# Leaving out semaphore waits that other waits cover, and clearing a gate buffer later, in a mixture-of-experts convolution on eight cores

**Trace summary.** One profiled execution on the slowest core, in us unless ns is written; L12 is line 12 of the kernel. 1 busy time (PEld: TensorE's weight loads), 2 busy tenths in 40 slices (PEclk: granted clock), 3 DMA queues, 4 the chain that ended last, 5 costly groups with the idle time before them and its releaser, 6 DMA issues.

```text
span 393.9 us, 7617 instructions; the slowest of 8 cores (380.4 to 393.9 us)
## 1 busy us (share of the span) xinstructions
PE 356.2 (90%) x1231; PEld 216.8 (55%) x1231; DVE 334.6 (85%) x496; ACT 264.1 (67%) x431; POOL 239.2 (61%) x310
## 2 busy tenths in 40 slices
PE   4898899999989998999797999999799999879982
PEld 3355566665556665466464566565466666455550
DVE  6245999998899997898697999898688899989893
ACT  1456587876757776777665777676667777657761
POOL 6032346774756766757654767666566677677753
PEclk9799999999999999999999999999989999989998
DMA  7975665898789998979567988888989765357564
GB/s 185 316 247 82 130 182 161 237 220 221 160 265 250 224 204 239 219 204 246 192 188 215 240 207 253 245 178 252 216 183 229 209 217 162 116 164 213 173 209 165
DMA packets 46598, 80.91 MB, mean 205 GB/s; under 512 B 6472, under 2 KB 8648, under 8 KB 46552
## 3 DMA queue, kind: packets, MB, share of 16 engines
q1 hardware_dynamic: 46264, 79.90, 75.8%
q10 hardware_dynamic: 288, 0.52, 0.4%
HBM read 53.79 MB, written 26.62 MB: 204 GB/s over the span
## 4 chain that ended last, share of the span: by engine, by line
PE 41%; DMA 31%; issue 11%; DVE 8%; ACT 5%; SPq 2%; DVEq 1%; POOL 0%; ACTq 0%; POOLq 0%
DMA gates<-gates_dram 23%; PE ps_tok L740 9%; DMA gates_dram<-weight_T 7%; PE ps_y L724 6%; PE ps_y L728 6%; PE ps_y L725 6%; PE ps_out L783 6%; PE ps_mix L783 4%; ACT ps_y L521 3%; DVE acc L662 2%; PE ps_logits L756 2%; DVE acc L686 2%; PE ps_logits L758 2%; SPq L337 2%; DVE ps_y L662 1%
## 5 line engine op out<-in xcount | busy, mean ns | idle before, releaser
L521 ACT ACTIVATE ps_y<-ps_y,shift 128x512 f32<-128x512 f32 x200 | 132.1, 662 | 35.2 <-PE ps_y L728 31.9
L457 POOL TENSOR_TENSOR mix<-acc 128x512 f32<-128x512 f32 x50 | 64.9, 1298 | 107.4 <-DVE acc L686 86.7
L724 PE MATMUL ps_y<-tok_hi,wT_hi 128*128 128x512 f32 x200 | 104.1, 520 | 21.8 <-DVE acc L662 15.0
L463 POOL TENSOR_TENSOR out_ring<-out_ring,x_ring 128x1024 f32<-128x1024 f32 x48 | 114.1, 2377 | 0.2 <-issue 0.2
L740 PE MATMUL ps_tok<-x_ring,w1T 128*128 128x512 f32 x176 | 84.6, 604 | 1.3 <-DVE w1T L581 0.8
L662 DVE TENSOR_TENSOR acc<-ps_y,gates 128x1024 f32<-128x1024 f32 x50 | 60.9, 1219 | 26.5 <-DMA gates<-gates_dram 26.5
L728 PE MATMUL ps_y<-tok_lo,wT_hi 128*128 128x512 f32 x200 | 79.6, 398 | 0.0
L725 PE MATMUL ps_y<-tok_hi,wT_lo 128*128 128x512 f32 x200 | 79.6, 398 | 0.0
L724 PEld LDWEIGHTS ps_y<-tok_hi,wT_hi 128*128 128x128 f32 x200 | 38.0, 190 | 71.5 <-issue 68.9
L676 DVE STREAM_SHUFFLE gates<-gates 128x1024 f32<-128x1024 f32 x50 | 67.6, 1352 | 0.1
L662 DVE TENSOR_TENSOR ps_y<-ps_y,gates 128x1024 f32<-128x1024 f32 x50 | 61.4, 1227 | 5.0 <-ACT ps_y L521 4.6
(11 more groups left out here) (75 smaller groups left out, 325.1 us busy)
## 6 DMA issues: line engine op xcount, KB each, us to landing
gates<-gates_dram SPq DMA_DIRECT2D x50, 512.0 KB, 7.6
x_ring<-x SPq DMA_DIRECT2D x48, 512.0 KB, 7.2
out<-out_ring SPq DMA_DIRECT2D x46, 512.0 KB, 5.1
out<-out_ring SPq DMA_DIRECT2D x8, 256.0 KB, 3.1
x_ring<-x SPq DMA_DIRECT2D x4, 256.0 KB, 8.4
gates<-gates_dram SPq DMA_DIRECT2D x50, 16.0 KB
gates_dram<-weight_T SPq DMA_DIRECT2D x25, 16.0 KB, 1.8
late_raw<-w_late ACTq DMA_DIRECT2D x1, 384.0 KB, 6.5
```

Of the source, the lines that this page charges most:

```text
L457: nc.gpsimd.tensor_tensor(mix[:, n % 2], acc[:, n % 2, 0], acc[:, n % 2, 1], ALU.add)\
L463: nc.gpsimd.tensor_tensor(out_ring[:, :, out_place(n)], out_ring[:, :, out_place(n)], x_ring[:, :, x_place(n)], ALU.add).then_inc(res_adde ...
L521: nc.scalar.activation(ps_y[:, e], ps_y[:, e], ACT.Silu, bias=shift[:, 1 + e:2 + e])\
L724: nc.tensor.matmul(where, wT_hi[:, m0 + k], hi[k], start=(k == 0), stop=False)
```

**Starting point.**

| what | us |
|---|---|
| time, median of 2 runs (lowest to highest) | 401.55 (400.74 to 402.37) |
| the profiled execution's own time | 395.44 |
| span of its slowest core, core 0 | 393.9 |
| spans of its cores | 380.4 to 393.9 |
| TensorE busy on core 0 | 356.2 (90%) |
| VectorE busy | 334.6 (85%) |
| ScalarE busy | 264.1 (67%) |
| POOL busy | 239.2 (61%) |
| chain that ended last: TensorE / DMA / issue | 41% / 31% / 11% |

**Computes.**

```python
def _bn_silu_nchw(y, g, b, m, v):
    scale = (g / jnp.sqrt(v + BN_EPS))[None, :, None, None]
    shift = (b - m * g / jnp.sqrt(v + BN_EPS))[None, :, None, None]
    return _silu(y * scale + shift)
B, C1, H, W = x.shape                      # 32, 256, 80, 80
x_in = _bn_silu_nchw(jnp.einsum('bchw,oc->bohw', x, w1), ...)
tokens = x_in.transpose(0, 2, 3, 1).reshape(-1, c_)       # c_ = 128
logits = tokens @ router_w.T + router_b                   # E = 4
topw, topi = jax.lax.top_k(jax.nn.softmax(logits, axis=-1), K)   # K = 2
topw = topw / jnp.sum(topw, axis=-1, keepdims=True)
wd = jnp.zeros((N, E), tokens.dtype).at[jnp.arange(N)[:, None], topi].set(topw)
center = ew[:, :, :, 1, 1]
ye = jnp.einsum('nc,eoc->neo', tokens, center)
ye = _silu(ye * inv[None] + (ebn_b - ebn_m * inv)[None])
out_moe = jnp.einsum('neo,ne->no', ye, wd)
x_out = _bn_silu_nchw(jnp.einsum('bchw,oc->bohw', out_moe, w3), ...)
return x_out + x
```

**Modification.** Many `wait_ge` are dropped: on VectorE, POOL and ScalarE those that guard a small buffer of the gates' chain against its reader of the pair before, on SyncE those for the readers of the gates' buffers, on TensorE those for the tokens' parts in `expert` and, for the second expert of a couple, the one on the products. The two experts of a couple share one semaphore `y_made`, set by the second. Experts 0 and 1 change places in the orders of TensorE and ScalarE. The clearing of the gates' rows (`memset`, 128 x 4096 elements) stands behind POOL's scaling of the late weights, in place of ahead of it, and has no semaphore.

```diff
-PE_ORDER = {"router": 5.3253, "expert0": -0.8039, "expert1": -0.1947, ...
+PE_ORDER = {"router": 5.3253, "expert0": -0.1947, "expert1": -0.8039, ...
-             "expert_silu0": 0.0636, "expert_silu1": 0.4357, ...
+             "expert_silu0": 0.4357, "expert_silu1": 0.0636, ...
...
             def gates_to_rows(n):
                 sp.wait_ge(gates_turned, pair(n) + 1)
-                if n >= 2 * PAIR_SLOTS:
-                    for m in (n - 2 * PAIR_SLOTS, n - 2 * PAIR_SLOTS + 1):
-                        sp.wait_ge(gates_in[m % GATE_SLOTS], 16 * (m // GATE_SLOTS + 1))
-                        sp.wait_ge(rows_in[m % GATE_SLOTS], 16 * (m // GATE_SLOTS + 1))
...
             def gates_to_all(n):
-                sp.wait_ge(gates_out, 16 * (pair(n) + 1))
-                if n >= GATE_SLOTS:
-                    sp.wait_ge(high_products, n - GATE_SLOTS + 1)
-                    sp.wait_ge(low_products, n - GATE_SLOTS + 1)
-                if n == 0:
-                    sp.wait_ge(rows_cleared, 1)
+                if n % 2 == 0:
+                    sp.wait_ge(gates_out, 16 * (pair(n) + 1))
...
-            nc.gpsimd.memset(gates[:, :, :, E - SPREAD:], 0.0).then_inc(rows_cleared, 1)
...  (POOL: one wait less in whole_logits, differences, signed_logits, turn_sign, last_add, residual, two in signs)
                                     bn_scale[:, 1:NBN].unsqueeze(2).broadcast_to([P, E + CO, P]), ALU.mult)\
                 .then_inc(late_folded, 1)
+            nc.gpsimd.memset(gates[:, :, :, E - SPREAD:], 0.0)
...
             def high_tokens(n):
                 act.wait_ge(tok_silu, n + 1)
-                if n >= TOK_SLOTS:
-                    for e in range(E):
-                        act.wait_ge(expert_done[e], n - TOK_SLOTS + 1)
...
             def expert_silu(n, e):
                 act.wait_ge(expert_done[e], n + 1)
-                nc.scalar.activation(ps_y[:, e], ps_y[:, e], ACT.Silu, bias=shift[:, 1 + e:2 + e])\
-                    .then_inc(y_made[e], 1)
+                silu = nc.scalar.activation(ps_y[:, e], ps_y[:, e], ACT.Silu, bias=shift[:, 1 + e:2 + e])
+                if e % 2 == 1:
+                    silu.then_inc(y_made[e // 2], 1)
 
             def output_silu(n, j):
                 act.wait_ge(out_done[j], n + 1)
-                if n >= OUT_CHUNKS:
+                if n >= OUT_CHUNKS and j == 0:
                     act.wait_ge(out_stored[n % OUT_CHUNKS], stored(n - OUT_CHUNKS))
...  (VectorE: one or two waits less in turn_logits, who_beats, ranks, flips, gaps, turn_gates, add_pairs)
             def products(n, e, where):
-                dve.wait_ge(gates_in[n % GATE_SLOTS], 16 * (n // GATE_SLOTS + 1))
-                for f in (e, e + 1):
-                    dve.wait_ge(y_made[f], n + 1)
...
             def mul01(n):
                 if n >= 2:
                     dve.wait_ge(mix_made, n - 1)
+                dve.wait_ge(gates_in[n % GATE_SLOTS], 16 * (n // GATE_SLOTS + 1))
+                dve.wait_ge(y_made[0], n + 1)
                 products(n, 0, acc[:, n % 2]).then_inc(low_products, 1)
...
             def mul23(n):
                 dve.wait_ge(rows_spread, n + 1)
+                dve.wait_ge(y_made[1], n + 1)
                 products(n, 2, ps_y[:, 2:4]).then_inc(high_products, 1)
...
-            def product(where, m0, hi, lo, lo_made, count):
+            def product(where, m0, hi, lo):
                 for k in range(len(hi)):
                     nc.tensor.matmul(where, wT_hi[:, m0 + k], hi[k], start=(k == 0), stop=False)
                     nc.tensor.matmul(where, wT_lo[:, m0 + k], hi[k], start=False, stop=False)
-                pe.wait_ge(lo_made, count)
...
             def expert(n, e):
-                if n == 0:
+                if n == 0 and e == 0:
                     pe.wait_ge(late_ready, 2)
-                elif e < 2:
+                elif n >= 1 and e == 0:
                     pe.wait_ge(low_products, n)
-                else:
+                elif n >= 1 and e == 2:
                     pe.wait_ge(sums_made, n)
-                pe.wait_ge(tok_hi_made, n + 1)
...
             def output(n, j):
-                pe.wait_ge(mix_made, n + 1)
+                if j == 0:
+                    pe.wait_ge(mix_made, n + 1)
```

More of the change, by code:

```diff
@@ L62 @@
 TINY = 1.1754943508222875e-38
-PE_ORDER = {"router": 5.3253, "expert0": -0.8039, "expert1": -0.1947, "expert2": -0.9119, "expert3": -1.0701,
+PE_ORDER = {"router": 5.3253, "expert0": -0.1947, "expert1": -0.8039, "expert2": -0.9119, "expert3": -1.0701,
             "output0": -2.9084, "output1": -3.1104, "conv": 7.8794}
 ACT_ORDER = {"token_silu": 8.4562, "high_tokens": 8.1367, "gap_tanh": 1.8324,
-             "expert_silu0": 0.0636, "expert_silu1": 0.4357, "expert_silu2": -0.2745, "expert_silu3": -0.4022,
+             "expert_silu0": 0.4357, "expert_silu1": 0.0636, "expert_silu2": -0.2745, "expert_silu3": -0.4022,
              "output_silu0": -2.0012, "output_silu1": -2.4936}
@@ L240, in moe_conv_kernel @@
         rows_in = [sem(f"rows_in{n}") for n in range(GATE_SLOTS)]
-        rows_cleared = sem("rows_cleared")
         rows_spread = sem("rows_spread")
         expert_done = [sem(f"expert_done{e}") for e in range(E)]
-        y_made = [sem(f"y_made{e}") for e in range(E)]
+        y_made = [sem(f"y_made{2 * h}{2 * h + 1}") for h in range(E // 2)]
         low_products = sem("low_products")
@@ L390, in whole_logits @@
                 pool.wait_ge(part_summed, pair(n) + 1)
-                if n >= 4:
-                    pool.wait_ge(signed_made, pair(n) - 1)
                 nc.gpsimd.tensor_tensor(logits[:, pair(n) % 2], part_sum[:, :, :],
@@ L399, in differences @@
                 pool.wait_ge(logits_made, pair(n) + 1)
-                if n >= 2:
-                    pool.wait_ge(beats_made, pair(n))
                 nc.gpsimd.tensor_tensor(
@@ L416, in signs @@
                 pool.wait_ge(flip_made, pair(n) + 1)
-                pool.wait_ge(half_made, pair(n) + 1)
-                if n >= 2:
-                    pool.wait_ge(sign_turned, pair(n))
                 nc.gpsimd.tensor_tensor(sign[:, :, :], flip[:, :, :], half[:, :, :], ALU.mult).then_inc(sign_made, 1)
@@ L424, in signed_logits @@
                 pool.wait_ge(sign_made, pair(n) + 1)
-                if n >= 2:
-                    pool.wait_ge(gap_made, pair(n))
                 nc.gpsimd.tensor_tensor(signed[:, :, :], sign[:, :, :], logits[:, pair(n) % 2], ALU.mult)\
@@ L433, in turn_sign @@
                 pool.wait_ge(tanh_made, pair(n) + 1)
-                if n >= 2:
-                    pool.wait_ge(weight_made, pair(n))
                 nc.gpsimd.tensor_tensor(turned_sign[:, :, :], sign[:, :, :],
@@ L454, in last_add @@
                 if n >= 2:
-                    for j in range(CO):
-                        pool.wait_ge(out_done[j], n - 1)
+                    pool.wait_ge(out_done[CO - 1], n - 1)
                 nc.gpsimd.tensor_tensor(mix[:, n % 2], acc[:, n % 2, 0], acc[:, n % 2, 1], ALU.add)\
@@ L460, in residual @@
             def residual(n):
-                for j in range(CO):
-                    pool.wait_ge(out_silu[j], n + 1)
+                pool.wait_ge(out_silu[CO - 1], n + 1)
                 nc.gpsimd.tensor_tensor(out_ring[:, :, out_place(n)], out_ring[:, :, out_place(n)],
@@ L513, in gap_tanh @@
                 act.wait_ge(gap_made, pair(n) + 1)
-                if n >= 2:
-                    act.wait_ge(sign_turned, pair(n))
                 nc.scalar.activation(tanh_gap[:, :], gap[:, :], ACT.Tanh).then_inc(tanh_made, 1)
@@ L592, in turn_logits @@
                 dve.wait_ge(router_done, n + 2)
-                if n >= 2:
-                    dve.wait_ge(part_summed, pair(n))
                 nc.vector.transpose(turned_logits[:, :, :].rearrange("p b c -> p (b c)"), ps_logits[:, 0:HALF])\
@@ L601, in who_beats @@
                 dve.wait_ge(ties_decided, pair(n) + 1)
-                if n >= 2:
-                    dve.wait_ge(rank_made, pair(n))
                 nc.vector.tensor_scalar(beats[:, :, :, :], diff[:, :, :, :], 0.0, None, ALU.is_gt)\
@@ L610, in ranks @@
                 dve.wait_ge(beats_made, pair(n) + 1)
-                if n >= 2:
-                    dve.wait_ge(flip_made, pair(n))
-                    dve.wait_ge(half_made, pair(n))
                 nc.vector.tensor_reduce(rank[:, :, :], beats[:, :, :, :], AX_X, ALU.add).then_inc(rank_made, 1)
             def flips(n):
-                dve.wait_ge(rank_made, pair(n) + 1)
-                if n >= 2:
-                    dve.wait_ge(sign_made, pair(n))
                 nc.vector.tensor_scalar(flip[:, :, :], rank[:, :, :], 2.0, 1.0, ALU.mult, ALU.subtract)\
@@ L637, in gaps @@
                 dve.wait_ge(signed_made, pair(n) + 1)
-                if n >= 2:
-                    dve.wait_ge(tanh_made, pair(n))
                 nc.vector.tensor_reduce(gap[:, :], signed[:, :, :], AX_X, ALU.add).then_inc(gap_made, 1)
@@ L644, in turn_gates @@
```

(18 more changed lines are left out.)

**Outcome.** New time over old: 0.9821, so faster.

The kernel after took 389.31 us (median of 11 runs, 387.87 to 407.37), the one before, in 10 runs beside it, 399.07 us (393.52 to 420.02). The ratio is 0.9821, with a 95% interval of 0.9771 to 0.9870: faster by 1.8%, or some 7 us.

What follows compares the result with a forecast made beforehand. The prediction took TensorE to bound the kernel in a steady stretch, with the slowest core's stalls for the gates on top. It summed 401.5 - 2 to about 400 us and expected 400.0 us, between 394.5 and 404.5.

Steps and rivals of the forecast that it cites:

- its start: The time of the kernel before from which the forecast subtracted its gain: 401.5 us.
- the prediction's sum: Whole kernel: 401.5 us less 2 us for all edits together, about 400 us.
- Met waits are hidden behind a busy engine: TensorE and VectorE in steady work: passing a long-met wait costs nothing, as expert matmuls start 0.23 to 0.24 us apart regardless.
- After a stall, about 0.05 us each, 18 times on VectorE and 11 times on TensorE: Restarts of engines run dry, on gates and first product: dropped met waits save about 1.5 us.
- The clearing moves into free time, worth 0: POOL at the start: its scaling waited 2.0 us for the norm's scale already, so it starts no sooner; worth 0.
- Shorter lists on SyncE and the renamed experts bring little: SyncE's gate transfers: 1 us or so over 25 pairs, partly the same time; expert order only renames two equal banks.

**Why the prediction missed.**

The prediction was 400.0 us, between 394.5 and 404.5, with about 1.5 us for the dropped waits and nothing for the clearing; the kernel took 389.3 us, 1.8% or some 7 us less than before (1.3 to 2.3%). Of the miss in the time, 2.5 us lie in its start: two runs of the kernel before had given 401.55 us, ten gave 399.07.

The main cause is the dropped waits. With POOL's clearing put back where it was and all other edits of the change in place (the waits above all, and the order of the experts) the time was 0.9845 of before (0.9787 to 0.9902), a gain of about 6 us, where the prediction's sum had 2. One of them was taken out alone: without the wait for the high tokens, which the experts on TensorE pass behind the wait that holds them, the old kernel took 0.993 of its time (0.988 to 0.999). The clearing, which no longer runs while VectorE prepares the norm, brings the first experts forward by 1.65 us; that this reaches the end is not shown. The old kernel with these two edits alone, the one wait out and the clearing moved, took 0.981 of its time (0.974 to 0.989), as large a gain as the whole change, but on two executions.

1. *Met waits are hidden behind a busy engine.* Right for the stretch that it was read from: experts' matmuls still start 0.22 to 0.24 us apart. What counts is what happens after a stall.

2. *After a stall, about 0.05 us each, 18 times on VectorE and 11 times on TensorE.* This term of the sum was mis-sized, in its count and in its price. The count of TensorE came from one row of the view of waits, those for the first product. The same view of core 0 has two rows more for the experts (us in total, times, longest).

```profile
PE ps_y L724 <- DVE acc L686: 5.4, 9, 2.0
...
PE ps_y L724 <- issue: 1.0, 6, 0.2
```

All of these are gaps of over 0.15 us; with the shorter ones TensorE stood idle before 31 experts in the mean of the cores. And a late wait costs 0.106 us there, not 0.05: behind the wait that binds, the sequencer passes the met one before it loads weights, 0.182 us from wait to load before and 0.076 after. VectorE's restart on the gates became 0.07 us shorter, from 0.23 to 0.16 us, at some 22 places. By these counts and prices the term would be 31 x 0.106 + 22 x 0.07 = 5 us, an estimate that takes all of it to reach the end. In the traces TensorE's idle time before experts is 14.2 to 19.0 us (mean of the cores) in the four kernels that keep the wait behind the binding one, and 9.8 to 14.3 us in the six that drop it or put it ahead.

3. *The clearing moves into free time, worth 0.* This step was wrong in its reasoning. It asked whether POOL had time and not whom POOL's work stopped. That POOL's scaling of the late weights would start no sooner was right (8.86 us after, 8.81 before, in the mean of the cores), but POOL's clearing of 3.5 us held two tiny casts of VectorE for 2.3 to 2.95 us in place of 0.17, and the norm's scale, the first weights and the first tokens all follow them. The chain that ended last had shown it in the kernel before: the first of these casts stands in it (start, duration, what).

```profile
3.69 2.93 DVE router_both L559
```

With the clearing behind the scaling, the experts start 1.65 us earlier in the mean of the profiled kernels. By the Trainium skill ("SBUF — State Buffer", section "Who interferes with whom") casts of VectorE can run in a two-port mode that shares a port with POOL, and whichever comes second is blocked for the whole instruction. The traces agree: the casts end 0.03 to 0.05 us behind the clearing wherever they overlap, on all cores of eight kernels, and are short where they don't.

4. *Shorter lists on SyncE and the renamed experts bring little.* For SyncE the trace agrees, though for another reason: the gates' write and their broadcast are issued 0.20 and 0.09 us sooner, but the write took longer, and from turned gates to broadcast it is 3.15 us after and 3.16 before. Putting POOL's dropped waits back into the new kernel left its time at 0.9801 of before (0.9705 to 0.9898). Neither SyncE's, VectorE's and ScalarE's lists nor the order of the experts were run alone. Together they are not shown to be nothing: all edits but the clearing's move gave 0.9845, the one wait for the high tokens 0.9934, a difference of some 3 us.

What stays open is how the gain divides. The one wait gave 2.6 us, with an uncertainty of 2.3. The clearing's 1.65 us are a start and not a time; moved in the old kernel without that wait, it seemed to bring the rest of the gain (0.9934 to 0.9814), moved in the new kernel nothing that can be told from noise (0.9845 to 0.9821). It is also not settled that the wait's late place is what costs. Put ahead of the wait that binds, it left the load at 0.076 us and the stretch from the first to the last expert at 335.7 us (340.0 before, 334.4 without the wait), but the time at 1.002 of before (0.995 to 1.009). And four further late waits, 16 us by count, lengthened that stretch by 2 to 3 us and the time, in one execution, by some 3.5. That most of a stall is absorbed where the gates' trip sets the pace is an argument, not something that was shown.

**What to carry to other kernels.**

Read a wait's price where the sequencer has run dry and not where it is ahead, and take it as an upper bound: a restart that was longer by 0.42 us at some 38 places cost 2 to 4 us and not 16. Count the stalls in all rows of the view and not in the longest alone. Before moving work on POOL, look at what VectorE does at that moment: an instruction of VectorE far longer than its size (here 16 columns in 2.9 us) that ends with one of POOL is being held, and whether that matters depends on what waits behind it: at the start the experts came 1.65 us later, while in the steady loop 17 us that VectorE got back brought no gain beyond the interval.

**What the runs showed of the hardware.**

- Two waits in a row start 0.105 or 0.126 us apart on TensorE, and most often 0.069 on VectorE, 0.061 on POOL, 0.055 on ScalarE and 0.051 on SyncE (trace before).
- With the shorter list on SyncE the gates' write is issued 0.20 us sooner, but takes 2.83 to 3.08 us in the mean of the three kernels that have it and 2.57 to 2.72 in the eight others; from turned gates to the issue of their broadcast it is 2.98 to 3.22 us and 3.01 to 3.16.
- VectorE's comparison of 128 columns takes 0.2 us alone, and ends 0.08 us behind POOL's running residual when they overlap, whether that has 1024 columns (1.31 us in the mean) or two halves of 512 (0.55 us).
- Freeing 17 us of VectorE, busy 85% of the span, gained no time beyond its interval (0.986 to 1.000).
